# A graph layer on one core: POOL waits at a bucket's 16th gather for the sums of the bucket ahead

## The chip, the cores and the metric

The kernel runs on one core of a Trainium2 chip, in one launch. The metric is the device time of an execution in microseconds (us). The engines are named as the profile names them: PE (TensorE), DVE (VectorE), ACT (ScalarE), POOL (GpSimd), SP (SyncE), each with a queue of its own instructions, which it takes in order; they meet at semaphores.

## What is computed

A relational graph layer over 6250 nodes of 128 features, 16 relations and 200000 edges (src, relation, dst). Cut to what matters:

```python
h = relu(layernorm(x))
dots = sum(h[src] @ tokeys.T * relations[rel] * (h[src] @ toqueries.T), 1) / 128
values = exp(dots)
fr = src + n * rel
values = values / segment_sum(values, fr)[fr]
output = segment_sum(values[:, None] * h[dst], fr).reshape(16, n, 128)
weights = einsum('rb,bij->rij', comps, bases_w)
out = x + relu(einsum('rij,rnj->ni', weights, output))
```

## The kernel before

The first stage (to about 410 us) multiplies every node's features with all 16 relation matrices and stores the rows in DRAM (Z), one row for each node and relation; beside it the edges are sorted into 49 buckets (NB) of 128 source nodes, about 4096 edges each, held as tiles of 128 edges. A small chain of DVE steps then makes a table of the buckets (`nt`, lines 695 to 732): among its columns `col(1)`, the number n of tiles of a bucket (31 to 34 here), and in `col(2)` and `col(3)` running totals of the semaphore counts that the bucket's gathers will have reached.

The second stage, the bucket loop, is a software pipeline. For each bucket b:

- SP joins the two runs of the bucket's records in DRAM (line 322), loads them (line 327), and stores the output of bucket b-2 (line 357).
- PE turns the records (line 1277), DVE makes the gather indices from them (line 784) and the one-hot tables (lines 774 and 776).
- POOL gathers the Z rows of the bucket's edges, one indirect DMA of 128 rows of 512 bytes for a tile (line 501), tiles 1 to n-1, into `Gbuf[b % 2]`; tile 0 is shared with the bucket before, and ACT copies it there (`shared_tile`, line 1101).
- PE counts the edges of each node and relation (`tables`, lines 1286 and 1296; `sum_counts`, lines 1307 and 1308); ACT copies the turned tables from PSUM (line 1111); DVE makes the weights (`weights`, line 807 first).
- PE looks the weights up for every edge (`lookups`, line 1317) and DVE makes the weighted one-hot `OW` of them (line 833).
- PE sums the bucket: 36 tiles in float32, 72 matmuls (`aggregate`, line 1329, "the sums" below; semaphore `acc`), and DVE finishes the output (line 841).

PE's order is: turn the records of b+1, tables and counts of b, sums of b-1, lookups of b. DVE's is: indices of b+1, counts and weights of b, tables of b+1, finish of b-1, weighted one-hot of b. The loops run over unrolled pairs (PE, ACT, SP) or fours (POOL, DVE) of buckets; `dyn(b)` says that b is a loop variable, so that the first two and the last buckets are written out.

At its head a gather of bucket b waits for the indices and, from b = 2 on, for the sums of b-2 (`acc` at b-1, lines 484 to 486), since they read the same half of `Gbuf`. Four further waits pace it: the tiles 1 to 29 are cut into four groups of up to eight with a landing semaphore each (`land`), and the first tile of a group waits until the group two before has landed. PE's sums wait for one group after another, and for the remaining tiles by `gat`; ACT's shared tile waits for all. PACED is 30, FLOOR 31, G 36, FIRSTK 1.

Of the kernel before, what the change touches and what calls it, by code (L numbers as in the profile page):

```python
# [32 lines left out]
def program(nc, x, src, dst, rel, tokeys, toqueries, relations, comps, bases_w, out):  # L33
# [8 lines left out]
    NB = -(-N // P)  # L42
# [7 lines left out]
    G = 36  # L50
# [23 lines left out]
    with ExitStack() as ctx:  # L74
# [308 lines left out]
        def _(pool):  # L383
# [96 lines left out]
            with pool.If(bad < 1):  # L480
                def gather(b, par, turn):
                    n = pool.value_load(ROWI[0:1, bass.ds(b, 1)], min_val=FLOOR, max_val=G)
                    pool.wait_ge(s["idx"], b + 1)
                    if dyn(b) or b >= 2:
                        pool.wait_ge(s["acc"], b - 1)
                        pool.wait_ge(s["shared"], b - 1)

                    pool.sem_inc(s["pool_go"], 1)

                    def group_landed(b, q):  # L490
                        pool.wait_ge(land[q], (b + 1) * 16 * len(group_tiles[q]))
                        pool.sem_inc(s["pool_go"], 1)

                    def tile(k):
                        if k < PACED and k == group_tiles[k // GROUP][0]:

                            if k >= 2 * GROUP:
                                group_landed(b, k // GROUP - 2)
                            elif dyn(b) or b >= 1:
                                group_landed(b - 1, k // GROUP + 2)  # L500
                        g.indirect_dma_start(Gbuf[par][:, k, :], None, Z, bass.IndirectOffsetOnAxis(IDX[turn][:, k:k + 1], 0))\  # L501
                            .then_inc(land[k // GROUP] if k < PACED else gat[par], 16)

                    def tail(k):
                        with pool.If(n > k):
                            tile(k)
                            if k + 1 < G:
                                tail(k + 1)

                    for k in range(FIRSTK, FLOOR):  # L510
                        tile(k)
                    tail(FLOOR)
# [19 lines left out]
        def _(dve):  # L532
# [187 lines left out]
            chain(v.tensor_scalar(PARI[:, 1:2], PARI[:, 0:1], 1, None, ALU.bitwise_and), "nt")  # L720
            chain(v.tensor_scalar(col(6), col(1), float(PACED), None, ALU.subtract), "nt")
            chain(v.tensor_tensor(col(3), col(6), PARI[:, 1:2], ALU.mult), "nt")
# [234 lines left out]
        def _(act):  # L957
# [124 lines left out]
            with act.If(bad < 1):  # L1082
# [7 lines left out]
                def shared_tile(b, par):  # L1090

                    last = act.value_load(ROWI[0:1, bass.ds(b + 6 * NB + 1, 1)], min_val=0, max_val=G - 1)
                    g_total = act.value_load(ROWI[0:1, bass.ds(b + (1 + par) * NB, 1)], min_val=16 * (FLOOR - PACED), max_val=16 * G * (NB + 1) // 2)
                    for q in range(4):
                        act.wait_ge(land[q], (b + 1) * 16 * len(group_tiles[q]))
                    act.wait_ge(gat[par], g_total)
# [34 lines left out]
        def _(pe):  # L1131
# [120 lines left out]
            t_.matmul(bank[0][0:NB, 2:3], upto16[:], NT[:, 7:8], start=True, stop=True).then_inc(s["nt_total"], 1)  # L1252
            pe.wait_ge(s["nt"], 33)
            t_.matmul(bank[7][0:1, 0:NB], NT[:, 1:2], identf[0:NB, 0:NB], start=True, stop=True)
# [13 lines left out]
            with pe.If(bad < 1):  # L1268
# [53 lines left out]
                def aggregate(b, par):  # L1322
# [7 lines left out]

                    for q in range(4):
                        pe.wait_ge(land[q], (b + 1) * 16 * len(group_tiles[q]))
                        for k in group_tiles[q]:
                            add(k, start=(k == FIRSTK))
                    pe.wait_ge(gat[par], g_total)
                    pe.sem_inc(s["pe_go"], 1)
                    if dyn(b) or b >= 1:
                        pe.wait_ge(s["shared"], b)
                    add(0)
                    for k in range(PACED, G):  # L1340
                        mm = add(k, stop=(k == G - 1))
# [70 lines left out]
```

## Time and profile before

| | us |
|---|---|
| median of 3 runs (lowest to highest) | 3075.16 (3070.01 to 3075.73) |
| the profiled execution | 3092.01 |
| its span, first to last instruction | 3090.2 |
| busy: POOL | 1652.3 (53%) |
| busy: PE matmuls / weight loads | 1511.4 (49%) / 1113.9 (36%) |
| busy: DVE | 1354.5 (44%) |
| busy: ACT | 462.4 (15%) |

The mean granted clock of TensorE is 0.674 of full speed. Times within the profile count from the span's start. PE's ends are modelled by the profiler, its starts are measured. "remote" as what ended a wait means that the profile names no instruction for it; "issue" means that the engine waited for nothing that the profile shows.

### The profile page before, as it was taken

The numbers are of one execution on the slowest core, as the hardware profiler recorded it, in microseconds if no ns is written. First come the engines' busy times: TensorE is split into PE (matmuls) and PEld (weight loads), VectorE is DVE, ScalarE is ACT, GpSimd is POOL, SyncE is SP. The second block draws the span as 40 slices with busy tenths as digits, with TensorE's granted clock in tenths as the row PEclk, the third lists the DMA queues.
The fourth block names the chain that finished last, engine by engine and source line by source line (L and its number), as shares of the span: only waits on it lengthen the run. The fifth ranks groups of instructions, "written<-read, shape, count | busy, mean of one in ns | idle before, by whom it ended". The sixth has DMA issues, their size and how long they took to land.

```text
span 3090.2 us, 33040 instructions
## 1 busy us (share of the span) xinstructions
PE 1511.4 (49%) x9072; PEld 1113.9 (36%) x9122; DVE 1354.5 (44%) x2384; ACT 462.4 (15%) x918; POOL 1652.3 (53%) x1804
## 2 busy tenths in 40 slices
PE   4999922444344444345444443444444444434345
PEld 3666612332233323233332332333332333323234
DVE  7999934334243433334243342434334343433333
ACT  4666601000010101000010100101000010100000
POOL 3444454655556464655646465564655556464653
PEclk8999965666666666656666666656656666666667
DMA  5444411111111111111111111111111111111111
GB/s 153 157 156 156 156 48 32 45 38 44 42 38 45 36 46 36 46 38 41 45 35 45 37 44 42 39 44 36 46 38 43 43 38 46 36 45 36 45 42 29
DMA packets 99826, 170.48 MB, mean 55 GB/s; under 512 B 32491, under 2 KB 48612, under 8 KB 99575
## 3 DMA queue, kind: packets, MB, share of 16 engines
q0 software_dynamic: 51776, 104.48, 13.1%
q1 hardware_dynamic: 47672, 65.57, 6.3%
q10 hardware_dynamic: 352, 0.14, 0.0%
q8 instruction: 10, 0.16, 0.0%
q14 instruction: 16, 0.13, 0.0%
HBM read 112.24 MB, written 59.59 MB: 56 GB/s over the span
## 4 chain that ended last, share of the span: by engine, by line
another core or an unknown queue 37%; issue 23%; DVE 19%; PE 15%; SPq 2%; DMA 1%; DVEq 1%; ACT 0%; POOLq 0%; ACTq 0%
PE bank L1209 6%; DVE arena L833 4%; DVE CX L798 3%; PE bank L1194 2%; DVE stage L776 2%; PE bank L1286 2%; DVE WC L809 1%; PE bank L1329 1%; DVE pay_all L792 1%; PE bank L1162 1%; DVE OHR L774 1%; PE bank L1317 1%; DVE pay_all L823 1%; DMA RL<-bucket_streams 1%
## 5 line engine op out<-in xcount | busy, mean ns | idle before, releaser
L501 POOL DMA_INDIRECT arena<-Z_messages,IDX x1568 | 1483.2, 946 | 1162.3 <-issue 967.3
L1329 PE MATMUL bank<-arena 128*128 128x128 f32 x3528 | 682.1, 350 | 696.4 <-issue 687.2
L1329 PEld LDWEIGHTS bank<-arena 128*128 128x128 f32 x3528 | 620.1, 260 | 759.3 <-issue 757.6
L807 DVE TENSOR_SCALAR WC<-bank 128x128 f32<-128x128 f32 x49 | 14.3, 292 | 1106.9 <-remote 1080.6
L1111 ACT COPY pay_all<-bank 128x1024 bf16<-128x1024 bf16 x147 | 108.0, 807 | 2152.5 <-remote 2131.8
L1317 PE MATMUL bank<-pay_all 128*128 128x256 bf16 x882 | 178.7, 346 | 309.0 <-DVE arena L833 236.6
L833 DVE TENSOR_TENSOR arena<-stage,bank 128x512 f32<-128x512 bf16 x441 | 268.8, 681 | 7.5 <-remote 7.1
L776 DVE TENSOR_TENSOR stage<-bank,NLF 128x4608 bf16<-128x4608 f32 x49 | 242.4, 4948 | 0.0
L1317 PEld LDWEIGHTS bank<-pay_all 128*128 128x128 bf16 x882 | 86.2, 113 | 383.6 <-DVE arena L833 292.1
L1286 PE MATMUL bank<-stage,OHR 128*128 128x512 bf16 (+1 forms) x392 | 176.3, 613 | 21.1 <-issue 16.7
L1209 PE MATMUL bank<-WT,HT 128*128 128x512 f32 x392 | 185.5, 613 | 0.0
L1277 PE MATMUL bank<-identf,RL 36*128 36x36 f32 x49 | 14.3, 291 | 338.9 <-DMA RL<-bucket_streams 228.2
L453 POOL DMA_INDIRECT bucket_streams<-REC,IDXW x50 | 54.2, 1084 | 199.4 <-ACT REC L1030 188.5
L792 DVE TENSOR_TENSOR pay_all<-bank,T 128x512 f32<-128x512 f32 x98 | 63.1, 686 | 203.7 <-issue 120.0
L1088 ACT COPY ORD<-OHR 128x2304 bf16<-128x2304 bf16 x49 | 103.5, 2112 | 268.8 <-DVE OHR L774 268.8
L746 DVE CAST RI<-bank 128x36 int32<-128x36 f32 x49 | 9.6, 196 | 299.3 <-PE bank L1277 166.6
L1277 PEld LDWEIGHTS bank<-identf,RL 36*128 36x128 f32 x49 | 8.8, 179 | 360.3 <-issue 360.3
L1042 ACT COPY stage<-bank 128x512 f32<-128x512 f32 x196 | 114.9, 586 | 35.7 <-PE bank L1209 34.6
L1307 PE MATMUL bank<-identf,VR 128*128 128x128 f32 x98 | 32.1, 423 | 160.0 <-DVE CX L798 95.6
L1286 PEld LDWEIGHTS bank<-stage,OHR 128*128 128x128 bf16 (+1 forms) x441 | 56.6, 138 | 127.9 <-issue 122.4
L1209 PEld LDWEIGHTS bank<-WT,HT 128*128 128x128 f32 x392 | 64.4, 189 | 82.5 <-ACT stage L1042 59.1
L798 DVE TENSOR_REDUCE CX<-pay_all 128x128 f32<-128x1024 f32 x49 | 91.4, 1865 | 0.0
(210 smaller groups left out, 1710.9 us busy)
## 6 DMA issues: line engine op xcount, KB each, us to landing
Z_messages<-stage SPq DMA_DIRECT2D x192, 256.0 KB
arena<-Z_messages,IDX POOLq DMA_INDIRECT x1568
X<-in_x SPq DMA_DIRECT2D x4, 768.0 KB, 12.9
out<-O SPq DMA_DIRECT2D x48, 64.0 KB
bucket_streams<-bucket_streams SPq DMA_DIRECT2D x97, 18.0 KB
arena<-in_L_gnn_bases_w SPq DMA_DIRECT2D x1, 1024.0 KB, 15.0
bucket_streams<-arena SPq DMA_DIRECT2D x1, 882.0 KB
RL<-bucket_streams SPq DMA_DIRECT2D x49, 18.0 KB
```

Source lines behind the costliest of these rows:

```text
L501: g.indirect_dma_start(Gbuf[par][:, k, :], None, Z, bass.IndirectOffsetOnAxis(IDX[turn][:, k:k + 1], 0))\
L776: v.tensor_tensor(OHN[par], over_b(iotaP, G), over_t(NLF[:], P), ALU.is_equal)\
L792: v.tensor_tensor(own8[:, 4 * h:4 * h + 4, :], bank[h][:, :].rearrange("p (t n) -> p t n", t=4), over_t(T8[:, 4 * h:4 * h + 4], P), ALU.mu ...
L798: v.tensor_reduce(CX[:], own8.rearrange("p t n -> p n t"), AX.X, ALU.add).then_inc(s["cx"], 1)
L833: v.tensor_tensor(OW[:, n:n + 4, :], OHN[par][:, n:n + 4, :], bank[LKB[k % 2][h]][:, :].rearrange("p (t n) -> p t n", t=4), ALU.mult)\
L1042: a.copy(ZS[par][:, k * 512:(k + 1) * 512], bank[4 + k % 2][:, :]).then_inc(s["z_sb"], 1)
L1088: a.copy(ORD[:], OHR[par][:].unsqueeze(2).broadcast_to([P, G, 4, R])).then_inc(s["ord"], 1)
L1111: a.copy(ORT[:, 8 * k:8 * k + n, :].rearrange("p k e -> p (k e)"), bank[TPB[k]][:, :].bitcast(BF16)[:, 0:n * P]).then_inc(s["oht"], 1)
L1209: t_.matmul(bank[4 + k % 2][:, :], HT[par][:], WT[:, 4 * k:4 * k + 4, :].rearrange("p r i -> p (r i)"), start=True, stop=True).then_inc(s[ ...
L1286: mm = t_.matmul(bank[k % 2][0:n * R, :], OHR[par][:, k // 2 * 8:k // 2 * 8 + n, :].rearrange("p k r -> p (k r)"), OHN[par][:, 4 * k:4 * k ...
L1317: mm = t_.matmul(bank[LKB[k % 2][m // 2]][:, m % 2 * 2 * P:(m % 2 + 1) * 2 * P], ORT[:, 4 * k + m, :], BD[:].rearrange("p t n -> p (t n)") ...
L1329: return t_.matmul(bank[2][:, 0:EMB], OW[:, k, :], Gbuf[par][:, k, :], start=start, stop=stop)
```

## The change

Ahead of tile 16 (`G // 2 - 2`, the 16th gather, since tile 0 isn't gathered), from bucket 1 on, POOL waits until the sums of bucket b-1 are done (`acc` at b). The four waits for landing groups are gone. All gathers of a bucket raise one semaphore, `gat`, and PE's sums wait for the whole bucket; only in the last bucket are the landing groups kept, in POOL's gathers and in PE's sums. ACT's shared tile waits for `gat` alone. The count in the bucket table is n-1 in place of n-30, and n-30 for the last bucket, which takes one more DVE step.

```diff
--- before.py
+++ after.py
@@ -479,6 +479,7 @@
             bad = pool.value_load(ROWI[0:1, 3 * NB:3 * NB + 1], min_val=0, max_val=16 * NB)
             with pool.If(bad < 1):
                 def gather(b, par, turn):
+                    last = not dyn(b) and b == NB - 1
                     n = pool.value_load(ROWI[0:1, bass.ds(b, 1)], min_val=FLOOR, max_val=G)
                     pool.wait_ge(s["idx"], b + 1)
                     if dyn(b) or b >= 2:
@@ -487,19 +488,13 @@
 
                     pool.sem_inc(s["pool_go"], 1)
 
-                    def group_landed(b, q):
-                        pool.wait_ge(land[q], (b + 1) * 16 * len(group_tiles[q]))
-                        pool.sem_inc(s["pool_go"], 1)
-
                     def tile(k):
-                        if k < PACED and k == group_tiles[k // GROUP][0]:
-
-                            if k >= 2 * GROUP:
-                                group_landed(b, k // GROUP - 2)
-                            elif dyn(b) or b >= 1:
-                                group_landed(b - 1, k // GROUP + 2)
+                        if k == G // 2 - 2 and (dyn(b) or b >= 1):
+
+                            pool.wait_ge(s["acc"], b)
+                            pool.sem_inc(s["pool_go"], 1)
                         g.indirect_dma_start(Gbuf[par][:, k, :], None, Z, bass.IndirectOffsetOnAxis(IDX[turn][:, k:k + 1], 0))\
-                            .then_inc(land[k // GROUP] if k < PACED else gat[par], 16)
+                            .then_inc(land[k // GROUP] if last and k < PACED else gat[par], 16)
 
                     def tail(k):
                         with pool.If(n > k):
@@ -718,7 +713,8 @@
             chain(v.tensor_copy(col(16), NTI[:, 1:2]), "nt")
             chain(v.tensor_scalar(col(1), col(16), 1.0, float(FLOOR), ALU.add, ALU.max), "nt")
             chain(v.tensor_scalar(PARI[:, 1:2], PARI[:, 0:1], 1, None, ALU.bitwise_and), "nt")
-            chain(v.tensor_scalar(col(6), col(1), float(PACED), None, ALU.subtract), "nt")
+            chain(v.tensor_scalar(col(6), PARI[:, 0:1], float(NB - 1), float(1 - PACED), ALU.is_equal, ALU.mult), "nt")
+            chain(v.scalar_tensor_tensor(out=col(6), in0=col(1), scalar=-1.0, in1=col(6), op0=ALU.add, op1=ALU.add), "nt")
             chain(v.tensor_tensor(col(3), col(6), PARI[:, 1:2], ALU.mult), "nt")
             chain(v.tensor_tensor(col(2), col(6), col(3), ALU.subtract), "nt")
 
@@ -1091,8 +1087,6 @@
 
                     last = act.value_load(ROWI[0:1, bass.ds(b + 6 * NB + 1, 1)], min_val=0, max_val=G - 1)
                     g_total = act.value_load(ROWI[0:1, bass.ds(b + (1 + par) * NB, 1)], min_val=16 * (FLOOR - PACED), max_val=16 * G * (NB + 1) // 2)
-                    for q in range(4):
-                        act.wait_ge(land[q], (b + 1) * 16 * len(group_tiles[q]))
                     act.wait_ge(gat[par], g_total)
                     act.sem_inc(s["act_go"], 1)
                     if dyn(b) or b >= 1:
@@ -1250,7 +1244,7 @@
 
             pe.wait_ge(s["nt"], 9)
             t_.matmul(bank[0][0:NB, 2:3], upto16[:], NT[:, 7:8], start=True, stop=True).then_inc(s["nt_total"], 1)
-            pe.wait_ge(s["nt"], 33)
+            pe.wait_ge(s["nt"], 34)
             t_.matmul(bank[7][0:1, 0:NB], NT[:, 1:2], identf[0:NB, 0:NB], start=True, stop=True)
             for p in range(2):
                 t_.matmul(bank[7][0:1, (1 + p) * NB:(2 + p) * NB], NT[:, 2 + p:3 + p], upto16[:], start=True, stop=True)
@@ -1328,16 +1322,20 @@
                     def add(k, start=False, stop=False):
                         return t_.matmul(bank[2][:, 0:EMB], OW[:, k, :], Gbuf[par][:, k, :], start=start, stop=stop)
 
-                    for q in range(4):
-                        pe.wait_ge(land[q], (b + 1) * 16 * len(group_tiles[q]))
-                        for k in group_tiles[q]:
-                            add(k, start=(k == FIRSTK))
+                    if not dyn(b) and b == NB - 1:
+                        for q in range(4):
+                            pe.wait_ge(land[q], 16 * len(group_tiles[q]))
+                            for k in group_tiles[q]:
+                                add(k, start=(k == FIRSTK))
+                        rest = range(PACED, G)
+                    else:
+                        rest = range(FIRSTK, G)
                     pe.wait_ge(gat[par], g_total)
                     pe.sem_inc(s["pe_go"], 1)
                     if dyn(b) or b >= 1:
                         pe.wait_ge(s["shared"], b)
-                    add(0)
-                    for k in range(PACED, G):
+                    add(0, start=(rest[0] == FIRSTK))
+                    for k in rest:
                         mm = add(k, stop=(k == G - 1))
                     mm.then_inc(s["acc"], 1)
```

## Rows read from the trace of the kernel before

**Rows 1.** The page: costliest groups (line, engine, names; busy, mean ns; idle, releaser).

```profile
L501 POOL DMA_INDIRECT arena<-Z_messages,IDX x1568 | 1483.2, 946 | 1162.3 <-issue 967.3
...
L1329 PE MATMUL bank<-arena 128*128 128x128 f32 x3528 | 682.1, 350 | 696.4 <-issue 687.2
...
L807 DVE TENSOR_SCALAR WC<-bank 128x128 f32<-128x128 f32 x49 | 14.3, 292 | 1106.9 <-remote 1080.6
```

**Rows 2.** Timeline, POOL, 1500 to 1616: start, us, line, names [idle before <-releaser].

```profile
1504.61 0.95 POOL L501 DMA_INDIRECT arena<-Z_messages,IDX  x1 [14.63 <-issue]
...
1543.38 0.95 POOL L501 DMA_INDIRECT arena<-Z_messages,IDX  x1 [0.30 <-issue]
1557.37 0.95 POOL L501 DMA_INDIRECT arena<-Z_messages,IDX  x1 [13.05 <-issue]
```

**Rows 3.** Timeline, PE matmuls, the same stretch.

```profile
1499.63 4.08 PE L1329 MATMUL bank<-arena 128*128 128x128 f32 x29
...
1525.71 2.96 PE L1329 MATMUL bank<-arena 128*128 128x128 f32 x13 [0.23 <-issue]
...
1532.78 0.37 PE L1329 MATMUL bank<-arena 128*128 128x128 f32 x1 [2.53 <-issue]
...
1549.59 6.88 PE L1329 MATMUL bank<-arena 128*128 128x128 f32 x49 [0.33 <-issue]
...
1591.31 2.93 PE L1329 MATMUL bank<-arena 128*128 128x128 f32 x12
...
1604.34 9.23 PE L1329 MATMUL bank<-arena 128*128 128x128 f32 x56 [1.02 <-issue]
```

**Rows 4.** Timeline, DVE and ACT, the same stretch.

```profile
1549.70 0.29 DVE L807 TENSOR_SCALAR WC<-bank 128x128 f32<-128x128 f32 x1 [25.45 <-remote]
...
1549.72 2.20 ACT L1111 COPY pay_all<-bank 128x1024 bf16<-128x1024 bf16 x3 [44.91 <-remote]
...
1604.51 0.29 DVE L807 TENSOR_SCALAR WC<-bank 128x128 f32<-128x128 f32 x1 [14.61 <-remote]
```

**Rows 5.** Timeline, POOL and DVE, a bucket of 31 gathers: first gather, restart.

```profile
1129.80 0.95 POOL L501 DMA_INDIRECT arena<-Z_messages,IDX  x1 [13.84 <-issue]
...
1173.54 0.29 DVE L807 TENSOR_SCALAR WC<-bank 128x128 f32<-128x128 f32 x1 [23.22 <-remote]
```

**Rows 6.** Chain of waits, SP's register instructions while gathers run.

```profile
1512.03 0.70 SPq L326
...
1513.45 0.69 SPq L326
```

**Rows 7.** Timeline, POOL, DVE and PE at the start of the bucket loop.

```profile
421.72 0.99 POOL L501 DMA_INDIRECT arena<-Z_messages,IDX  x1 [9.59 <-DVE IDX L784]
...
492.47 0.29 DVE L807 TENSOR_SCALAR WC<-bank 128x128 f32<-128x128 f32 x1 [53.58 <-remote]
504.38 1.28 DVE L833 TENSOR_TENSOR arena<-stage,bank 128x512 f32<-128x512 bf16 x2 [0.19 <-issue]
512.78 4.30 DVE L833 TENSOR_TENSOR arena<-stage,bank 128x512 f32<-128x512 bf16 x7 [7.12 <-remote]
...
525.83 9.36 PE L1329 MATMUL bank<-arena 128*128 128x128 f32 x72
...
537.60 5.49 DVE L833 TENSOR_TENSOR arena<-stage,bank 128x512 f32<-128x512 bf16 x9
```

**Rows 8.** Stretches, sums 0 to sums 47: us, busy (x) by engine, PEclk, DMA.

```profile
535.20:3069.70 2534.50, 1114.03 (x5688) 834.37 (x5734) 938.63 (x1683) 210.41 (x234) 1421.63 (x1503) 0.63 0.16 41
```

**Rows 9.** Timeline, PE, the last two sums.

```profile
3062.69 7.04 PE L1329 MATMUL bank<-arena 128*128 128x128 f32 x40 [1.72 <-issue]
...
3075.80 10.97 PE L1329 MATMUL bank<-arena 128*128 128x128 f32 x72 [1.40 <-DVE arena L833]
```

**Rows 10.** DMA issues (KB, us to landing); timeline, DVE, the bucket table.

```profile
bucket_streams<-REC,IDXW POOLq DMA_INDIRECT x50, 2.4
...
403.11 0.14 DVE L721 TENSOR_SCALAR NT<-NT 49x1 f32<-49x1 f32 x1
403.29 0.15 DVE L722 TENSOR_TENSOR NT<-NT,PARI 49x1 f32<-49x1 f32 x1
```

## The prediction

> **What bounds the kernel now.** First the page: no engine is busy for more than 53% of the span, and the group with the most idle time ahead of it on DVE is the restart of the weight chain, line 807: 1106.9 us, nearly all put down to "remote", that is, to no instruction the profile can name [rows 1]. So I read the bucket loop engine by engine over two buckets in the middle, POOL first.
>
> POOL issues a bucket's gathers without a break, one each 1.25 us, then stands still for 13 us, and starts again 0.9 us after the sums end: sums of bucket 18 end at 1503.71, gather 20 begins at 1504.61; sums of bucket 19 end at 1556.47, gather 21 begins at 1557.37 [rows 2, 3]. No step inside a bucket is longer than 1.3 us, so the waits for landing groups cost nothing today; what holds POOL is the wait at the head of gather(b+1) for the sums of b-1.
>
> Then PE. Sums 19 begin at 1525.71, 22.0 us after sums 18 ended, and their data landed long before. Thirteen matmuls run, then one comes each 1.4 to 2.8 us, until at 1549.59 the other 49 run in 6.88 us [rows 3]. At 1549.70 DVE and at 1549.72 ACT go on too, both after a signal of PE whose instructions had started over 24 us earlier, ACT's (transposes) before DVE's (counts) [rows 4]. SP is slow in the same stretch, 0.70 us for a register instruction [rows 6], while DVE, ACT and POOL run at their usual pace. So while gathers run, PE and SP get on with an instruction now and then, and what PE signals is late.
>
> When does it end? 6.3 us after the last gather starts. Measured from the first gather: 43.7 us for 31 gathers [rows 5], 45.1 for 32 (1504.61 to 1549.70), 47.1 for 33 (1557.37 to 1604.51) [rows 2, 4], 91.1 for the 65 of buckets 0 and 1 (421.72 to 512.78) [rows 7]. That is about **1.4 us a gather**, more than the 1.25 at which they are issued. After it the rest of the sums takes 6.8 us (49 matmuls) to 9.1 us (56) [rows 3, 4], and then POOL may start. The period is the series 0.9 + 32 x 1.4 + 0.5 + rest, and 47 such periods fill 2534.5 us with 1503 gathers [rows 8]: 53.93 each, so the mean rest is 7.7. These end at the end of sums 47, 3069.73.
>
> **The change, part by part.**
>
> *The four landing waits leave POOL, ACT's and PE's four go too.* Worth nothing: POOL's step is the same 1.25 us across them, and the data of the sums has been there for 30 us.
>
> *The new wait ahead of tile 16.* Behind it on POOL lie the bucket's other gathers (17 where n is 33) and the 15 first of the next bucket, whose own head wait, for the same sums, is then already met. So from the end of one sums to the end of the next POOL still issues one bucket's worth of gathers without a break: 17 of bucket b and 15 of b+1 in place of 32 of b+1. Both ends of the series stay: the restart 0.9 us behind the sums, the 1.4 us a gather, the rest of the sums. Nothing is gained or lost in the steady state from this; the difference lies at the two ends of the loop.
>
> *Who waits for the gathers behind the wait.* ACT's shared tile and PE's sums of bucket b now need landings that come 0.9 + 16 x 1.25 + 2.4 = 23.3 us after the sums of b-1; the 2.4 us is that of POOL's other indirect DMA [rows 10], an estimate for these. ACT has nothing to do in that time but wait for PE's late signal at some 45 us: covered by 22 us. PE's sums start 22.0 us after the last ones in 31 of 47 periods, and 34.8 in a row of the other kind [rows 3]; only the first kind is pushed, by some 2.4 us. Bounds: nothing, since the restart is set by the gathers and the spaced matmuls by what PE is allowed, not by when it asks; or 0.18 us for each us, from the two rows of rest (6.8 against 9.1 for a start 12.8 us later), which is 0.43 a period, 13 in all. I take half a matmul, 0.08 us, x 31 = **+2.5**, near the lower end, because the spaced matmuls of the first row are only ten in 21 us. The Trainium skill ("TensorE: Matmul & The Clock Gate", "Architectural detail") gives PE a queue of 64 instructions; if that queue sets how many matmuls start ahead, the later start costs nothing and the sum is 2.5 lower. The 18 transposes, 4 count matmuls and 13 sums started ahead of the first spaced one [rows 3] make 70 with their weight loads, which agrees roughly.
>
> *The start, a gain.* Today 65 gathers run in a row before the first sums; then 33 + 15 = 48 will, and POOL is silent until sums 0 end. PE's hold ends at 421.72 + 48 x 1.4 + 0.5 = 489.4 in place of 512.8. DVE's weight chain restarts there and not at 492.47, 3.1 earlier. The weighted one-hot begins 11.9 behind it (492.47 to 504.38), and takes the 5.5 us of an undisturbed bucket, where it now takes 12.7, stopped for 7.1 [rows 7]: 7.2 more. Sum 10.3; tables and sums 0 (9.36 us for 72, undisturbed [rows 7]) follow as now. Bounds: 7.2 (no earlier restart) to 12.7 (hold over 6.3 us after the last gather, 486.9). I take **-10.4**.
>
> *The end, a loss.* Today all gathers have landed when sums 47 end at 3069.73, and sums 48 end 17.0 us later, at 3086.77 [rows 9]. Then 15 gathers of bucket 48 still have to be issued: last start 0.9 + 14 x 1.25 = 18.4 us after sums 47, landed at 20.8. The sums by groups (the old code, kept for this bucket alone) have 14 to 26 matmuls left then, at 0.15 us (10.97 / 72 [rows 9]) 2 to 4 us; the hold ends at 0.9 + 15 x 1.4 + 0.5 = 22.4. Lower bound 20.8 + 2.8 = 23.6, loss 6.6; upper 18.4 + 6.3 + 7.5 = 32.2 (a whole rest behind a hold as today), loss 15. I take 24.9, **+7.9**: nearer the lower, since 92 of the 144 loads and matmuls have their data by 12 us and can be out before.
>
> *Counts.* Before the first sums 17 fewer gathers, behind the last 15 more, so the 47 periods hold 1505: 2 x 1.4 = **+2.8**. One more DVE step in the bucket table, 0.18 us with its gap [rows 10]: **+0.2**.
>
> **Sum**: -10.4 + 7.9 + 2.8 + 2.5 + 0.2 = +3.0 us against this profile's 3092.0 (span 3090.2 and 1.8 around it). That profile lies 16.9 over the median of the runs, 3075.2; on it the forecast is **3078 us**. Bounds: low -12.7 + 6.6 + 2.8 + 0 + 0.2 = -3; high -7.2 + 15 + 2.8 + 13 + 0.2 = +24.
>
> **Rivals.** *Late record loads.* In 16 periods SP reaches its loads after the slow stretch has begun, and sums start some 34 us in; those sums rest longer (9.1 against 6.8), but gather counts differ too. A later start of the others lengthens their rest, which puts SP's store and loads ahead of the slow stretch more often. If all 16 vanish, at about 1.2 us each, -19: 3059. For: SP's place follows the rest; against: the shift is only a tenth of a us. Chance 0.10.
>
> *The sums go free.* What stalls PE might not be the number of gathers but gathers beside sums, and a POOL that halts would let the sums run in 9.4 us. Sums b would then start at 24 and end at 34, before POOL is through its 32 gathers at 41; period 41, 47 x 13 less: 2465. Against: the halt comes behind 15 gathers that start when the sums get their data, so the two still meet. Chance 0.05.
>
> *Slower: the sums wait too late.* Half of each bucket is now asked for only when the sums ahead are done. If PE takes up the wait for the whole bucket late, in the slow stretch at 1.4 us an instruction, none of the 72 matmuls is out at the restart, and the rest is 9.4 us [rows 7] to 11.0 us [rows 9] in place of 7.7: +1.7 to +3.3 a period, +80 to +155, so 3155 to 3230. It decides from a start of the sums some 36 us behind the last; nothing in the sum puts it past 24. Chance 0.10. The Trainium skill ("DMA: Bandwidth & Descriptors", "Rules for kernel authors") has a rule for this side: issue a DMA early and wait for it late; the change asks late. No row of before has sums that wait for data, so it isn't borne out here.
>
> *The wait doesn't hold.* It would if the sums were done when POOL comes to tile 16: 18.8 us after its first gather, where they end 52 us after it (1504.61 to 1556.47). Time 3075, chance 0.03.
>
> **How the numbers follow.** Forecast 0.72, and within it the ends and the later start leave some 8 us either way: same 0.34, slower 0.23, faster 0.15. Some 0.2% (6 us) is about what a measurement of this kernel can tell. Late loads and free sums add 0.15 to faster, late sums 0.10 to slower, no hold 0.03 to same. So faster 0.30, same 0.37, slower 0.33. The range takes the bounds and the late loads: 3075 - 3 - 19 = 3053 to 3075 + 24 = 3099; stretched to 3104 for sums that start a little later than worked out. Free sums and late sums stay outside.
>
> **What would show it.** Right: POOL's idle time moves from the bucket's head to the step before the 16th gather, about 14 us; 32 gathers without a break between two sums; line 807 still restarting 6.3 us behind the last of them; sums 0 ending near 525 and not 535; sums 48 ending 23 to 32 us behind sums 47. Wrong: a restart while gathers run, or one that isn't 1.4 us a gather; sums that begin later than 26 us after the last ones in the periods with early loads; a period far from 54 us.

## The result, and the profile after

The changed kernel ("after" below) takes 3080.77 us (median of 20 runs, 3075.92 to 3085.55), the kernel before 3072.12 (20 runs, 3069.26 to 3075.73): ratio 1.0025 with a 95% interval of 1.0018 to 1.0032, so 5.5 to 9.8 us slower. The forecast was +3 us. The profiled execution of after has 3077.91 (span 3076.2). The one of before that the prediction was read from has 3092.01 and is long for its kernel, so a second one was taken, **before again** (3074.71, span 3073.0); from here on "before" is that one.

The groups of the bucket loop in after (page: line, engine, names; busy, mean ns; idle before, releaser); they answer to [rows 1]:

```profile
L496 POOL DMA_INDIRECT arena<-Z_messages,IDX x1568 | 1483.1, 946 | 1170.6 <-PE bank L1323 627.1
...
L803 DVE TENSOR_SCALAR WC<-bank 128x128 f32<-128x128 f32 x49 | 14.3, 292 | 1158.7 <-remote 1157.9
...
L1095 ACT COPY arena<-arena 128x128 f32 x48 | 14.3, 298 | 1058.9 <-DMA arena<-Z_messages,IDX 996.7
```

POOL is as idle as it was, but 627 us of it now stand against PE's sums (L1323), at the new wait. The weight chain (DVE, L803) still waits for a signal that nothing names. ACT's shared tile (L1095) now waits for data.

The start in after, timeline of POOL, DVE and PE; it answers to [rows 7]:

```profile
421.36 0.99 POOL L496 DMA_INDIRECT arena<-Z_messages,IDX  x1 [9.41 <-DVE IDX L780]
...
485.42 0.29 DVE L803 TENSOR_SCALAR WC<-bank 128x128 f32<-128x128 f32 x1 [47.03 <-remote]
496.76 5.49 DVE L829 TENSOR_TENSOR arena<-stage,bank 128x512 f32<-128x512 bf16 x9
...
510.83 9.90 PE L1323 MATMUL bank<-arena 128*128 128x128 f32 x72
```

The same in before again:

```profile
488.35 0.29 DVE L807 TENSOR_SCALAR WC<-bank 128x128 f32<-128x128 f32 x1 [48.65 <-remote]
501.64 1.28 DVE L833 TENSOR_TENSOR arena<-stage,bank 128x512 f32<-128x512 bf16 x2 [1.30 <-remote]
510.75 1.29 DVE L833 TENSOR_TENSOR arena<-stage,bank 128x512 f32<-128x512 bf16 x2 [7.82 <-remote]
514.28 3.08 DVE L833 TENSOR_TENSOR arena<-stage,bank 128x512 f32<-128x512 bf16 x5 [2.25 <-PE bank L1317]
...
525.89 9.16 PE L1329 MATMUL bank<-arena 128*128 128x128 f32 x72
```

Sums 0 end at 520.7 in place of 535.1. Three us come from the earlier restart (485.42 for 488.35) and some 12 from the chain behind it, which is no longer broken up: the weighted one-hot takes 5.5 us in one piece, not 15.7 in three. The sums themselves take 0.7 longer.

The 47 periods from the end of sums 0 to the end of sums 47 (stretch, us, busy and count by engine, clock, DMA share, GB/s), in after:

```profile
520.70:3045.50 2524.80, 1146.69 (x5736) 848.03 (x5734) 937.99 (x1683) 214.62 (x234) 1423.44 (x1505) 0.63 0.16 41
```

and in before again, against [rows 8] of the first profile:

```profile
535.10:3052.70 2517.60, 1145.21 (x5735) 840.95 (x5733) 939.41 (x1683) 210.42 (x234) 1421.65 (x1503) 0.63 0.16 41
```

So the periods are 53.72 us against 53.57, with 1505 gathers against 1503; the first profile's 53.93 were not typical. The end of after, POOL and PE; it answers to [rows 9]:

```profile
3046.35 0.95 POOL L496 DMA_INDIRECT arena<-Z_messages,IDX  x1 [11.96 <-PE bank L1323]
3048.43 0.94 POOL L496 DMA_INDIRECT arena<-Z_messages,IDX  x1 [1.13 <-issue]
...
3064.68 0.94 POOL L496 DMA_INDIRECT arena<-Z_messages,IDX  x1 [0.30 <-issue]
3067.72 4.83 PEld L1323 LDWEIGHTS bank<-arena 128*128 128x128 f32 x26 [7.36 <-DMA arena<-Z_messages,IDX]
3067.72 5.02 PE L1323 MATMUL bank<-arena 128*128 128x128 f32 x26 [7.17 <-DMA arena<-Z_messages,IDX]
```

The last 15 gathers are issued behind sums 47, and sums 48 end 27.2 us after them; in before again 16.9.

Start -14.3, periods +7.2, end +10.3 make +3.2, which is the difference of these two spans; the medians differ by 8.65, because this execution of after lies 2.9 under its median and before again 2.6 over the median of its kernel.

What the forecast didn't have is in the periods. One of them in after, POOL, DVE, PE and ACT:

```profile
613.32 0.95 POOL L496 DMA_INDIRECT arena<-Z_messages,IDX  x1 [0.31 <-issue]
...
619.36 8.29 PE L1323 MATMUL bank<-arena 128*128 128x128 f32 x52 [0.33 <-issue]
619.49 0.29 DVE L803 TENSOR_SCALAR WC<-bank 128x128 f32<-128x128 f32 x1 [19.15 <-remote]
...
628.46 0.95 POOL L496 DMA_INDIRECT arena<-Z_messages,IDX  x1 [14.20 <-PE bank L1323]
631.31 0.94 POOL L496 DMA_INDIRECT arena<-Z_messages,IDX  x1 [1.90 <-issue]
632.55 0.95 POOL L496 DMA_INDIRECT arena<-Z_messages,IDX  x1 [0.30 <-issue]
...
651.56 3.33 PE L1323 MATMUL bank<-arena 128*128 128x128 f32 x14 [1.59 <-DMA arena<-Z_messages,IDX]
651.58 0.30 ACT L1095 COPY arena<-arena 128x128 f32 x1 [23.00 <-DMA arena<-Z_messages,IDX]
...
673.62 0.29 DVE L803 TENSOR_SCALAR WC<-bank 128x128 f32<-128x128 f32 x1 [25.19 <-remote]
```

POOL stops behind its 15th gather (613.32) and goes on 0.8 us after the sums end (627.65). But its first step behind the wait, from that gather to the next, takes 2.85 us (628.46 to 631.31), not 1.25. I call that a **stumble**: it happens at the first or second step behind the wait in 12 buckets of after, 7 times by 0.8 and 5 times by 1.6 us, 13.5 us together; at bucket 45 the wait itself ends 2.4 us late. With it and without the last bucket's, 15.1 us lie in the 47 periods. The bucket's number is a multiple of three each time (3, 6, 9, 12, 21, 24 and so on to 48). No step of before again within a bucket exceeds 1.3 us. A stumble isn't absorbed: here 31 gathers run to the restart in 45.2 us (628.46 to 673.62), where in buckets of after without a stumble they take 43.4 to 43.7.

### The profile page after: what moved, and what is told of

It reads as the page before. It is cut to its first block, busy times and chain, and to the rows that moved or that the text cites. A ratio compares the mean times of both kernels' runs of the same rounds, so it can differ in the third digit from the quotient of the medians.

```text
span 3076.2 us, 32474 instructions
## 1 busy us (share of the span) xinstructions
PE 1549.2 (50%) x9121; PEld 1131.2 (37%) x9122; DVE 1354.6 (44%) x2385; ACT 467.4 (15%) x918; POOL 1652.1 (54%) x1804
## 4 chain that ended last, share of the span: by engine, by line
another core or an unknown queue 34%; issue 24%; DVE 18%; PE 17%; POOL 3%; DMA 2%; SPq 1%; DVEq 1%; POOLq 0%; ACT 0%; ACTq 0%
PE bank L1203 6%; DVE arena L829 4%; PE bank L1323 3%; POOL arena L496 3%; DVE CX L794 2%; PE bank L1188 2%; DVE stage L772 1%; DVE WC L805 1%; PE bank L1156 1%; DVE pay_all L788 1%; PE bank L1280 1%; PE bank L1311 1%; DVE OHR L770 1%; DMA arena<-Z_messages,IDX 1%
## 5 line engine op out<-in xcount | busy, mean ns | idle before, releaser
L1323 PE MATMUL bank<-arena 128*128 128x128 f32 x3528 | 693.1, 354 | 760.5 <-issue 668.7
L1323 PEld LDWEIGHTS bank<-arena 128*128 128x128 f32 x3528 | 633.2, 265 | 823.1 <-issue 810.3
L803 DVE TENSOR_SCALAR WC<-bank 128x128 f32<-128x128 f32 x49 | 14.3, 292 | 1158.7 <-remote 1157.9
L1280 PE MATMUL bank<-stage,OHR 128*128 128x512 bf16 (+1 forms) x441 | 197.9, 617 | 3.3 <-DVE arena L829 3.2
L1095 ACT COPY arena<-arena 128x128 f32 x48 | 14.3, 298 | 1058.9 <-DMA arena<-Z_messages,IDX 996.7
```

What stands on the lines that cost most here:

```text
L1280: mm = t_.matmul(bank[k % 2][0:n * R, :], OHR[par][:, k // 2 * 8:k // 2 * 8 + n, :].rearrange("p k r -> p (k r)"), OHN[par][:, 4 * k:4 * k ...
L1323: return t_.matmul(bank[2][:, 0:EMB], OW[:, k, :], Gbuf[par][:, k, :], start=start, stop=stop)
```

## The experiments

**Before again** (the kernel before, no edit).

> The kernel before, unchanged, for a second profile. The first profiled execution (3092.0) lies 16.9 us over the median of its runs. Theory: that execution was long all through its bucket loop, so a typical one has the same start and end and shorter periods: sums 0 end near 535, sums 48 end 17 us behind sums 47, and the 47 periods are 53.5 us each instead of 53.93. Rival: the excess lies in the start or the end, outside the 47 periods, which are again 53.9; then the start or end terms of the forecast were read from an odd execution.

The theory held: sums 0 end at 535.1, sums 48 end 16.9 us behind sums 47, and the period is 53.57. The excess of the first profile lay in its loop, so the start and end terms of the forecast weren't read from an odd execution.

**The wait alone**, in the kernel before, whose landing groups all stay:

```
+                        if k == G // 2 - 2 and (dyn(b) or b >= 1):
+                            pool.wait_ge(s["acc"], b)
+                            pool.sem_inc(s["pool_go"], 1)
```

> The new wait ahead of tile 16 is put into the kernel before; the landing groups and POOL's waits for them stay, in every bucket. Theory (series): the wait moves 17 gathers out of the start and 15 into the end, so -14.5 and about +10 us as in the trace of after, and 2 more gathers in the periods, +2.8; PE begins its sums with the first landing group, whose data is there, so the later start of sums isn't paid: 3072 - 14.5 + 10 + 2.8 = 3070 us, and sums start 22 us behind the sums ahead. Rival: the slow part of the change is the wait itself (half of the gathers come later), not the whole sums: then 3081 as in after.

3079.58 us, ratio 1.0025 (1.0016 to 1.0035): the rival's number. Start (521.5) and end (26.7) moved as in after, and sums start 22.3 us (median) behind the ones ahead. Here POOL stumbles 6 times, and twice the wait ends 1.6 us late, 8.3 us together. So the theory's parts are there, but it didn't know of the stumbles; and the rest of the sums behind the restart is longer, 7.78 us on average for 7.65 in before again (buckets 2 to 45 in both).

**Whole sums alone**: after without its wait.

```
-                        if k == G // 2 - 2 and (dyn(b) or b >= 1):
-
-                            pool.wait_ge(s["acc"], b)
-                            pool.sem_inc(s["pool_go"], 1)
```

> The changed kernel without its new wait: POOL waits only at a bucket's head, sums are whole but for the last bucket. Theory: all data of a bucket has landed some 10 us before its sums begin, so one wait for the whole bucket costs what four cost: no change, 3072 us within 2, start and end as in the kernel before (535 and 17). Rival: whole sums cost something of their own in each period (the restart of the weight chain, or fewer matmuls out ahead of the slow stretch): 3080 to 3085.

3068.55 us, ratio 0.999 (0.998 to 0.9999): neither, a gain of about 3 us. The periods show one source: from the end of the sums to POOL's next gather it is 0.81 us where it was 0.93. The wait for a landing group that stood ahead of a bucket's first gather was always met, but POOL came to it behind the wait for the sums, on the path: 47 x 0.12 = 5.6 us, which the interval of the medians (0.3 to 6.1 us) takes in. No stumbles.

**The wait ahead of tile 8 and of tile 24.**

```
-                        if k == G // 2 - 2 and (dyn(b) or b >= 1):
+                        if k == 8 and (dyn(b) or b >= 1):
```

> The changed kernel with its wait ahead of tile 8 instead of tile 16: 25 gathers of a bucket stand behind the wait. Theory (the later start of sums is paid): data of a bucket lands 0.9 + 24 x 1.25 + 2.4 = 33 us behind the sums ahead, so all sums start like the late ones of the trace of after, whose periods are 1.4 us longer (54.89 against 53.49): 38 x 1.4 = +53, start another 8 gathers shorter (-7), end 8 gathers longer (+10): 3081 + 56 = 3137 us. Rival A (the start of the sums doesn't matter, only the gathers between two sums): start -7, end +10: 3084. Rival B (late sums, as in the forecast: none of the matmuls is out at the restart): rest 9.4 to 11 in place of 7.6, 47 x 1.8 to 3.4: 3165 to 3240.

3058.82 us, ratio 0.9965 (0.9951 to 0.9978): faster than before, and far from each number. The group of the sums over the whole span:

```profile
L1323 PE MATMUL bank<-arena 128*128 128x128 f32 x3528 | 664.6, 354 | 713.0 <-DMA arena<-Z_messages,IDX 425.1 <-issue 276.2 <-DVE arena L829 1.4
```

and the 47 periods:

```profile
513.20:3016.80 2503.60, 1116.42 (x5735) 823.09 (x5734) 939.57 (x1683) 214.62 (x234) 1420.02 (x1505) 0.63 0.16 42
```

PE waits 425 us for gathered data, sums start 33.5 us behind the ones ahead in every bucket, and yet the period is 53.27, shorter than in before. So a start that is 11 us later costs nothing, and with it the theory and rival B fall. The rest behind the restart is 7.48 us on average (7.65 in before again). No stumbles. Start -21.9 and end +19.8 nearly cancel, as rival A had it, but its 3084 was 25 us too much.

> The changed kernel with its wait ahead of tile 24: 9 gathers of a bucket stand behind the wait. Theory (ends and stumbles): sums 0 end 8 gathers later than in after, +7 (528), the tail is 8 gathers shorter, -10 (17 us), periods as in whole_alone, 53.4, plus POOL's stumbles, steps of 2.0 or 2.8 us in place of 1.25 one or two gathers behind the wait, which after has in 12 buckets (13.5 us) and tile8 in none. If stumbles go with a wait within a bucket whose place is late in it: 3072 - 7 + 0 - 3 + 3 + 14 = 3079. Rival (stumbles belong to tile 16 alone): none here, 3065.

3060.58 us, ratio 0.9954 (0.994 to 0.9967); no stumbles: the rival. Sums 0 end at 524.8 (-10.2). And the end costs next to nothing (17.1 us against 16.9):

```profile
3039.78 0.94 POOL L496 DMA_INDIRECT arena<-Z_messages,IDX  x1 [12.54 <-PE bank L1323]
...
3045.05 11.07 PE L1323 MATMUL bank<-arena 128*128 128x128 f32 x72 [1.40 <-DVE arena L829]
...
3047.27 0.95 POOL L496 DMA_INDIRECT arena<-Z_messages,IDX  x1 [0.30 <-issue]
```

The last 7 gathers start by 3047.27, before sums 48 need them. This place takes the gain at the start and doesn't pay at the end.

**Where POOL's code lies**: after, with eight waits that are long met at each bucket's head.

```
                     pool.sem_inc(s["pool_go"], 1)
+                    for _ in range(8):
+                        pool.wait_ge(s["const"], 3)
```

> The changed kernel with eight waits, on a semaphore that was met long ago, at the head of each bucket on POOL, where they run while the gather ahead is still at work; the wait ahead of tile 16 stays. It asks whether POOL's stumbles (steps of 2.0 or 2.8 us one or two gathers behind that wait, 12 of them in after, 13.5 us together) depend on where POOL's instructions lie. Theory (they do: with the wait ahead of tile 8 or 24 there are none): fewer or none, start -14 and end +10 stay, and the time falls to 3067 to 3072 us. Rival (they belong to a wait ahead of tile 16, wherever the code lies, through what the other engines do at that time): as many, 3081 us.

3082.66 us, ratio 1.0034 (1.0022 to 1.0046): the rival. The very same 12 gathers stumble as in after (numbers 113, 210, 306, 402, 687, ... of 1568), by the same amounts, in one trace of each. So chance is unlikely, and this shift of the code changed nothing. Nor is code being loaded: from 690 to 2890 us no packet of a queue for instructions moves in after, and 10 of the 12 stumbles lie there. Tile 16 is no condition either: the kernel with 64 rows a gather (below), whose only wait that holds is the one at the head, has four stumbles there, and five head waits that end 2.4 us late, all in buckets 4, 7, 10, 13, 16, 19, 37, 40 and 43, again three apart or a multiple of it. What sets them stays open. The kernels with the wait ahead of tile 8, ahead of tile 24 or, with whole gathers, at the head alone had none.

The next six kernels are about what bounds both kernels: the stretch in which PE and SP get on with an instruction now and then.

**Bytes or rows?** The kernel before, with 256 B of each row, and with 64 rows a gather (in both the sums are of other data):

```
-                        g.indirect_dma_start(Gbuf[par][:, k, :], None, Z, bass.IndirectOffsetOnAxis(IDX[turn][:, k:k + 1], 0))\
+                        g.indirect_dma_start(Gbuf[par][:, k, 0:EMB // 2], None, Z.rearrange("n (t e) -> (n t) e", t=2), bass.IndirectOffsetOnAxis(IDX[turn][:, k:k + 1], 0))\
```
```
+                        g.indirect_dma_start(Gbuf[par][0:P // 2, k, :], None, Z, bass.IndirectOffsetOnAxis(IDX[turn][0:P // 2, k:k + 1], 0))\
```

> The kernel before, whose gathers fetch 256 B of each row in place of 512 (the first half of a row's columns, from other rows; the sums are of other data), with as many gathers and rows. Theory (the hold goes by rows or gathers): restart still 6.3 us behind the last gather, period 53.5, time 3072. Rival (it goes by bytes): 0.7 us a gather, so that nothing is left of the hold when the last gather starts: restart 1 us behind it or less, period 48 or less, 2810 or less.

> The kernel before, whose gathers fetch 64 rows in place of 128 (partitions 0 to 63; the other half of the sums' data stays zero), with as many gathers. Theory (the hold goes by rows, 11 ns each): 0.7 us a gather, so POOL's own step sets the pace, the restart comes with the last gather or before it, and the period falls to 32 x 1.25 + 9 = 49 or lower, 2850 or less; more if POOL's step gets shorter with the rows. Rival (it goes by gather instructions): 1.4 us each as before, restart 6.3 us behind the last, 3072.

3075.41 and 3088.26 us (one run each). A bucket of each, first gather, last gather, restart. Half the bytes, 32 gathers:

```profile
1018.86 0.94 POOL L501 DMA_INDIRECT arena<-Z_messages,IDX  x1 [12.90 <-issue]
...
1057.55 0.94 POOL L501 DMA_INDIRECT arena<-Z_messages,IDX  x1 [0.30 <-issue]
1064.08 0.29 DVE L807 TENSOR_SCALAR WC<-bank 128x128 f32<-128x128 f32 x1 [18.48 <-remote]
```

Half the rows, 32 gathers:

```profile
1025.88 0.91 POOL L501 DMA_INDIRECT arena<-Z_messages,IDX  x1 [15.60 <-issue]
...
1063.48 0.91 POOL L501 DMA_INDIRECT arena<-Z_messages,IDX  x1 [0.30 <-issue]
1070.56 0.29 DVE L807 TENSOR_SCALAR WC<-bank 128x128 f32<-128x128 f32 x1 [25.43 <-remote]
```

From first gather to restart it is 45.2 and 44.7 us, as with whole gathers (45.1 on average for 32 in before again). The 1.4 us belong to the gather instruction, not to its bytes or rows. With 64 rows POOL steps in 1.21 us, so the restart falls 7 us behind the last gather instead of 6.3: what is issued faster waits longer.

**The pace of the gathers.** Small fills on POOL between the gathers of the kernel before, first with a drain, then without:

```
+                        for _ in range(1):
+                            g.memset(zrow[:, :], 0.0)
+                            g.drain()
```
```
+                        for i in range(3 if k < FLOOR else 0):
+                            g.memset(zrow[:, 3 * k + i:3 * k + i + 1], 0.0).then_inc(s["paced"], 1)
                         g.indirect_dma_start(Gbuf[par][:, k, :], None, Z, bass.IndirectOffsetOnAxis(IDX[turn][:, k:k + 1], 0))\
```

(Cut from the second: a wait at each bucket's head for the fills of the buckets ahead. The kernel with one fill has 1 in place of each 3.)

> The kernel before, with a small POOL fill (32 x 128, 0.2 us in the trace of before) and a drain behind each gather, so that gathers come every 1.5 to 1.7 us instead of 1.25. Theory A (the slow stretch of PE and SP is a backlog: gathers are issued each 1.25 us and worked off each 1.4): with the spacing above 1.4 there is no backlog, PE isn't held, the weight chain restarts while gathers still run, the sums go through beside them, and a period is POOL's alone, 32 x 1.6 + 1 = 52 us or, with a shorter wait for the sums, less: 3072 to 2950. Theory B (PE is held as long as gathers run, whatever their pace): restart still behind the last gather, by 1 to 6 us, period 0.9 + 32 x 1.6 + 1 to 6 + 7.6 = 59 to 65: 3330 to 3600 us.

5769.01 us, since the drain waits out each gather: steps of 3.3 us. It still answers the question. The restart of the weight chain, all 49:

```profile
L810 DVE TENSOR_SCALAR WC<-bank 128x128 f32<-128x128 f32 x49 | 14.3, 292 | 63.4 <-PE bank L1311 63.4
```

63 us of idle time in place of 1068 in before again, and it is put down to PE by name. The restart comes 15 to 19 us after a bucket's first gather, with gathers on both sides of it. In before again the group reads:

```profile
L807 DVE TENSOR_SCALAR WC<-bank 128x128 f32<-128x128 f32 x49 | 14.3, 292 | 1068.6 <-remote 1067.3
```

Gathers that are far enough apart don't hold PE; that it is the distance and not the drain isn't settled by this kernel.

> The kernel before with one small POOL fill (32 x 1, 0.12 us in the trace of before) ahead of each of a bucket's first 30 gathers, without a drain: gathers every 1.35 to 1.45 us. Theory A (PE and SP are slow because gathers are issued each 1.25 us and worked off each 1.4): the backlog shrinks to almost nothing, so that the weight chain restarts 15 to 25 us into the burst as in the kernel with a drain (15 us), the sums run beside the gathers, POOL hardly waits, period 32 x 1.4 + 1 = 46 us: about 2715 us. Theory B (the slow stretch goes with any closely spaced gathers): restart 1 to 6 us behind the last gather, period 0.9 + 31 x 1.4 + 1 to 6 + 7.7 = 53 to 58 us: 3050 to 3280.

> As the kernel with one small POOL fill ahead of each gather, with three: gathers every 1.55 to 1.75 us, well above 1.4. Theory A: no backlog at all, PE and SP at their own pace from the first gather, restart 15 us into the burst, period 32 x 1.65 + 1 = 54 us or a little less: about 3070, all of it POOL's own time. Theory B: 0.9 + 31 x 1.65 + 1 to 6 + 7.7 = 61 to 66 us: 3420 to 3650.

One fill: 3096.13 us, and the step stayed at 1.25 us: the fill fits into POOL's gap. Yet POOL stops by itself near the end of each burst:

```profile
667.57 0.94 POOL L505 DMA_INDIRECT arena<-Z_messages,IDX  x1 [0.39 <-issue]
669.69 0.95 POOL L505 DMA_INDIRECT arena<-Z_messages,IDX  x1 [1.06 <-issue]
672.48 0.95 POOL L505 DMA_INDIRECT arena<-Z_messages,IDX  x1 [1.51 <-issue]
674.58 0.95 POOL L505 DMA_INDIRECT arena<-Z_messages,IDX  x1 [0.83 <-issue]
...
679.75 0.94 POOL L505 DMA_INDIRECT arena<-Z_messages,IDX  x1 [0.30 <-issue]
683.02 0.29 DVE L811 TENSOR_SCALAR WC<-bank 128x128 f32<-128x128 f32 x1 [19.36 <-remote]
```

These stops take 3.2 us a bucket, a mean pace of 1.36 us, and don't move the restart: it is 45.3 us after the first gather, as ever, and only 3.3 behind the last. (The time of this one run is 24 us over that of before.)

Three fills: 2784.2 us (one run), 9% faster than before. First gather, a late fill, restart and last gather of a bucket:

```profile
1522.52 0.94 POOL L505 DMA_INDIRECT arena<-Z_messages,IDX  x1 [0.60 <-issue]
...
1539.68 0.09 POOL L504 MEMSET zrow<- 32x1 f32 x1 [1.42 <-issue]
...
1543.46 0.29 DVE L811 TENSOR_SCALAR WC<-bank 128x128 f32<-128x128 f32 x1 [5.11 <-remote]
...
1564.92 0.94 POOL L505 DMA_INDIRECT arena<-Z_messages,IDX  x1 [0.30 <-issue]
```

The step is 1.27 us. POOL stops of itself here too, between its fills some 12 and 24 gathers into a bucket; with these stops the mean is 1.41 a gather, and now the restart falls some 22 us ahead of the last gather. The numbers expected for both were wrong, because a fill hardly lengthens the step. Theory A's line between held and free, a mean pace of 1.4, fits both, but 1.41 is too near to it to be a test, and POOL's stops are pauses that nobody placed.

**Pauses without any added instruction**: the kernel before, whose POOL waits at three tiles for the landing of the group directly ahead.

```
-                        if k < PACED and k == group_tiles[k // GROUP][0]:
-
-                            if k >= 2 * GROUP:
-                                group_landed(b, k // GROUP - 2)
-                            elif dyn(b) or b >= 1:
-                                group_landed(b - 1, k // GROUP + 2)
+                        if k in (GROUP, 2 * GROUP, PACED):
+                            group_landed(b, {GROUP: 0, 2 * GROUP: 1, PACED: 3}[k])
```

> The kernel before, whose POOL waits for landing groups are moved so that they hold: ahead of tile 8 for the landing of tiles 1 to 7, ahead of tile 16 for tiles 8 to 15, ahead of tile 30 for tiles 24 to 29, that is, for the group directly ahead; no instruction is added. Theory A (a queue behind POOL is worked off one gather each 1.4 us, and PE and SP get their turn only when it is empty): 14 gathers at most run without a break, which leaves 14 x 0.15 = 2.1 us of backlog, and a pause of about 2 us (landing some 3.2 us behind the last issue, less the step of 1.25) empties it; restart 10 to 20 us into the burst, while gathers run; POOL sets the period, 32 x 1.25 + 3 x 2 + 1 = 47 us: 2770 us. Theory C (the many small fills, not the pace, let PE go on in the kernel with three fills): restart still behind the last gather, and the pauses are paid in full: period 53.5 to 60, 3072 to 3380 us.

**2720.15 us** (2718.11 to 2721.2), ratio 0.8854 (0.8839 to 0.8869). POOL, PE and DVE in one bucket:

```profile
1500.70 0.94 POOL L497 DMA_INDIRECT arena<-Z_messages,IDX  x1 [0.30 <-issue]
1503.94 0.95 POOL L497 DMA_INDIRECT arena<-Z_messages,IDX  x1 [2.29 <-issue]
...
1510.59 10.46 PE L1325 MATMUL bank<-arena 128*128 128x128 f32 x72
...
1515.74 0.29 DVE L803 TENSOR_SCALAR WC<-bank 128x128 f32<-128x128 f32 x1 [6.57 <-remote]
1517.71 0.95 POOL L497 DMA_INDIRECT arena<-Z_messages,IDX  x1 [4.07 <-issue]
...
1533.97 0.95 POOL L497 DMA_INDIRECT arena<-Z_messages,IDX  x1 [0.30 <-issue]
1537.29 0.95 POOL L497 DMA_INDIRECT arena<-Z_messages,IDX  x1 [2.37 <-issue]
```

A pause is a step of 3.3 us (median; the one that ends at 1517.71 takes 5.0 and is an exception), and three in a bucket do what 13 us of standing still at the bucket's head [rows 2] never did: here all 72 matmuls of a sum run in 10.5 us beside the gathers (under 12 us in 26 of the 49 buckets; the median in before again is 30), and POOL goes through its buckets with hardly a wait for sums. The weight chain in the list of waits (us in total, times, longest):

```profile
DVE WC L803 <- remote: 206.8, 31, 17.4
```

207 us for the signal that nothing names, where before again has 1067. The period is POOL's own, 32 x 1.25 + 6.6 = 46.6 us (measured 46.52). It is theory A's picture and nearly its number; theory C falls, since no instruction was added. SP, though, is not set free: it has 107 instructions of 0.7 us in ten periods (buckets 20 to 30), before again 115.

## Why the prediction was right or wrong

**What bounds the kernel: right.** The 1.4 us a gather against 1.25 at which they are issued hold from bucket 2 on in every kernel whose gathers run without pauses (43.7, 45.1 and 46.5 us to the restart for 31, 32 and 33 in before again, means). That this is a backlog, with PE held until it is gone, fits the pace of 1.36 us, which left the restart where it was, and above all the three pauses. The prediction took the hold as given, though. Its rival "the sums go free" was near the remedy: a halt does free the sums, if it comes when the queue is still short.

**The series is kept: right.** In the 47 periods after has two more gathers and the same restart, 6.2 us (median) behind the last gather.

**The start: right, the size short.** -14.3 for -10.4, over the bound of -12.7. The one-hot came to its 5.5 us. The term that was mis-sized is what it took in before: 15.7 us in the second profile, 12.7 in the first; and weights to one-hot went from 13.3 to 11.3. That the restart moved by 3 as worked out is luck: it was put at 489.4, 48 x 1.4 + 0.5 behind the first gather, and came at 485.42, 64.1 behind it; before again restarts 4 us ahead of the first profile too. In the first profile this restart falls while gathers still run (492.47, where PE's hold was read to end at 512.8), so the 1.4 us a gather don't set it.

**The end: right, the size short.** +10.3 for +7.9. The last gather starts 19.1 us behind sums 47 and not 18.4 (a stumble); the last matmuls start 3.0 us behind it, where 2.4 were taken for the landing; and these 26 take 5.0 us, 0.19 each, and not 2 to 4.

**The later start of the sums, +2.5: wrong.** Tile 8 moves it by 11 us, not by 2, and nothing is paid. The bound of 0.18 us for each us came from two rows of [rows 3] that differ in more than their start. The Trainium skill ("TensorE: Matmul & The Clock Gate", "Architectural detail") has a queue of 64 instructions on PE. The prediction's reading of it, that the later start then costs nothing, agrees with tile 8 (33.5 us, nothing paid); that the queue is the cause no run shows. The rival "sums wait too late" falls with the same run up to a start of 33.5 us; from 36 us on it wasn't tried.

**The landing waits are worth nothing: wrong.** The one ahead of a bucket's first gather was met, but it stood behind the wait that ends last: 0.12 us x 47 = -5.6. A wait that never holds still has a price on the path.

**Nothing else in the steady state: wrong.** Stumbles, +15.1. Without them the sum below would be negative, and the kernel with the wait ahead of tile 24, which has none, is faster than before; no run has the wait ahead of tile 16 without them.

The sum by rows: -14.3 + 10.3 + 2.8 - 5.6 + 15.1 = +8.3; the medians differ by 8.65. The two spans that the rows come from differ by 3.2 only; the 5 us between are in no term, and most of them lie in the restart, which comes 6.24 us behind the last gather in after and 6.36 in before again (medians), some 5 us over the periods. So the sum can be trusted to some 5 us. For tile 24 it is -10.2 + 0.3 + 2.8 - 5.6 = -12.7 (measured -14.4), for the padded kernel -11.1 + 10.3 + 2.8 - 5.6 + 15.1 = +11.5 (+10.8). For tile 8 it is -21.9 + 19.8 + 2.8 - 5.6 = -4.9, and -12.8 was measured: the shorter rest (44 x 0.17 = 7.5) is in none of my terms, and why it is shorter stays open. For the wait alone it is +2 and 7.9 was measured; there the rest is 0.13 us longer a period, 5.7 us in all.

So the forecast of +3 was near by luck: gains at the start and at POOL's head that I had too small, and a cost of the later start that isn't there, went against an end that I had too cheap and a loss that I didn't have. The **late record loads** fell from 20 periods to 6 (buckets 2 to 45), as that rival had it, without its gain: the rest is 7.62 us for 7.65.

## What to carry over

When one engine feeds a queue a little faster than it is worked off, the others can pay for its whole backlog: look for a wait that ends a fixed time behind the *last* item, and slow the feeder down rather than moving its one long halt about. A wait for data that was asked for just now can then be the cheapest pause there is. Price every wait on the path at its own instruction, met or not, and look at the first steps behind a new wait.

## What the runs showed of the hardware

While gathers run 1.21 to 1.36 us apart, each is worked off in 1.4 us (43.7, 45.1 and 46.5 us to the restart for 31, 32 and 33), and PE and SP come to one instruction in 0.7 us or in multiples of it, whatever the gathers' rows (64 or 128) and bytes (256 or 512 a row); DMA is at a share of 0.19 in that time (628.5 to 673.0 in after). Three pauses a bucket, each 2 us beyond a step, set PE free for most of the time: 22 steps over 0.6 us between matmuls of a sum in ten periods, where before again has 102. SP keeps its 0.7 us. With one fill added, POOL itself falls into steps of 2.1, 2.8 and 3.5 us some 30 us into a burst. Which queue it is, no row says.

Behind a wait ahead of the 16th gather, POOL's first or second step is 0.8 or 1.6 us longer in certain buckets, the same ones in two kernels and all multiples of three; the kernel with 64 rows a gather has such steps behind the wait at the head, in buckets three apart. Waits ahead of tile 8, ahead of tile 24 or, with whole gathers, at the head had none of it.

The Trainium skill ("DMA: Bandwidth & Descriptors", "Rules for kernel authors") says to issue a DMA early and to wait for it late. Here the fastest kernel waits for its gathers right behind their issue, ratio 0.8854; where the issue itself holds other engines, the measurement speaks against the rule.
